# Half of the normalised rows in front of both FFNs computed on GpSimd instead of VectorE

### What does this kernel compute?

```python
def _layernorm(x, axis=-1, eps=1e-05):
    m = jnp.mean(x, axis=axis, keepdims=True)
    v = jnp.var(x, axis=axis, keepdims=True)
    return (x - m) / jnp.sqrt(v + eps)

# in each layer
h = _layernorm(x) * (1 + ca) + sa
x = x + ga * attn(h, ...)
h = _layernorm(x) * (1 + cb) + sb
x = x + gb * ffn(h, ...)
```

### Which lines change?

For odd `q`, VectorE computes tiles 0 and 1 of a chunk and GpSimd tiles 2 and 3. GpSimd starts tile 2 as soon as the reciprocal root is done, and waits for VectorE's two tiles ahead of tile 3; the last instruction on GpSimd then raises the semaphore that TensorE's transposes wait for. A new semaphore, `s_xa`, says that VectorE's half is done. The normalisations with even `q`, in front of the attentions, stay as they were.

```diff
--- before.py
+++ after.py
@@ -648,6 +648,7 @@
         s_xb = sem("output_bias_added")
         s_mv = sem("ln_stats_ready")
         s_rstd = sem("ln_rstd_ready")
+        s_xa = sem("first_half_normed")
         s_xh = sem("normed_ready")
         s_fill = [sem(f"slot_filled{b}") for b in range(len(SLOT_BANK))]
         s_free = [sem(f"slot_drained{b}") for b in range(len(SLOT_BANK))]
@@ -735,6 +736,9 @@
 
         def split_of(q, tc):
             return s_low, nth["lh", q, tc]
+
+        def nth_odd(q, tc):
+            return NCH * (q // 2) + tc + 1
 
         def in_buffer(j, count):
 
@@ -945,6 +949,17 @@
                     pool.wait_ge(s_xh, j - 1)
                 nc.gpsimd.tensor_tensor(rstd[:, j % 2, :], vare[:, :], half[:, :], ALU.pow).then_inc(s_rstd, 1)
 
+            def normed_rest(q, tc):
+                j = nth["nm", q, tc] - 1
+                pool.wait_ge(s_rstd, j + 1)
+                pool.wait_ge(*filled("op", q // 2, tc))
+                for t in (2, 3):
+                    if t == 3:
+                        pool.wait_ge(s_xa, nth_odd(q, tc))
+                    ins = nc.gpsimd.tensor_scalar(xh[:, 1, t, :], x_sb[:, tc * TPC + t, :], mv[:, j % 2, t, 0:1],
+                                                  rstd[:, j % 2, t:t + 1], ALU.subtract, ALU.mult)
+                ins.then_inc(s_xh, 1)
+
             def scale_wo(y):
                 pool.wait_ge(s_mod, y + 1)
                 pool.wait_ge(s_wattn, (128, 208)[y])
@@ -1082,6 +1097,8 @@
                     pace = filled(*it)
                 if it[0] == "st":
                     reciprocal_root(*it[1:])
+                elif it[0] == "nm" and it[1] % 2:
+                    normed_rest(*it[1:])
                 elif it[0] == "ws":
                     low_weights()
                 elif it[0] == "wo":
@@ -1752,9 +1769,11 @@
                 return ins
 
             def normed(q, tc):
-                if ("na", q, tc) not in nth:
+                if q % 2 and ("na", q, tc) not in nth:
+                    normed_two(q, tc, 0).then_inc(s_xa, 1)
+                elif q % 2 == 0:
                     normed_two(q, tc, 0)
-                normed_two(q, tc, 1).then_inc(s_xh, 1)
+                    normed_two(q, tc, 1).then_inc(s_xh, 1)
 
             def low_parts(item):
                 y, tc, side = item[1:]
@@ -1975,7 +1994,7 @@
                 elif it[0] == "st":
                     stats_of(*it[1:])
                 elif it[0] == "na":
-                    normed_two(*it[1:], 0)
+                    normed_two(*it[1:], 0).then_inc(s_xa, 1)
                 elif it[0] == "nm":
                     normed(*it[1:])
                 elif it[0] == "ql":
```

### What did one profiled run look like?

One profiled execution on the slowest core, in us unless ns is written; L12 is line 12 of the kernel. 1 busy time (PEld: TensorE's weight loads), 2 busy tenths in 40 slices (PEclk: granted clock), 3 DMA queues, 4 the chain that ended last, 5 costly groups with the idle time before them and its releaser, 6 DMA issues. The chain is left out here.

```text
span 1533.6 us, 35188 instructions
## 1 busy us (share of the span) xinstructions
PE 1396.2 (91%) x13292; PEld 582.3 (38%) x13292; DVE 1183.6 (77%) x1530; ACT 1037.4 (68%) x2052; POOL 343.9 (22%) x472
## 2 busy tenths in 40 slices
PE   6887898999999998986999999999999999999988
PEld 4443333333333454441333333333333333247764
DVE  6686897898884045888999979997999789627665
ACT  3255676777788741221999989998999889964432
POOL 2401221100000041223140047202200040144234
PEclk9999999999999998996999999999999999999999
DMA  7811120111000003224100200000000000013453
GB/s 225 162 34 40 52 73 27 43 31 35 1 2 2 1 15 70 49 49 109 40 7 12 49 2 7 7 7 6 7 7 7 7 2 2 15 66 98 143 160 116
DMA packets 56867, 68.51 MB, mean 45 GB/s; under 512 B 9819, under 2 KB 52379, under 8 KB 55963
## 3 DMA queue, kind: packets, MB, share of 16 engines
q1 hardware_dynamic: 53635, 57.87, 14.4%
q0 software_dynamic: 3072, 8.39, 1.8%
HBM read 45.26 MB, written 26.74 MB: 47 GB/s over the span
## 5 line engine op out<-in xcount | busy, mean ns | idle before, releaser
L1818 DVE TENSOR_REDUCE mpart<-psum 128x2 f32<-128x1024 f32 (+2 forms) x832 | 913.1, 1155 | 103.1 <-PE psum L1241 84.6
L1546 ACT ACTIVATE probs<-psum 128x512 f32<-128x512 f32 (+3 forms) x1664 | 846.1, 573 | 164.4 <-PE psum L1272 90.6
L1297 PE MATMUL psum<-probs,v_region 128*17 128x256 f32 (+2 forms) x6144 | 492.5, 393 | 11.6 <-ACT out_sb L1561 7.8
L1241 PE MATMUL psum<-key_region,row_region 50*128 50x512 f16 (+3 forms) x1664 | 320.7, 378 | 60.6 <-DVE mpart L1818 45.8
L1272 PE MATMUL psum<-row_region,key_region 52*128 52x512 f16 (+3 forms) x1664 | 348.1, 377 | 18.1 <-ACT probs L1546 13.0
L1272 PEld LDWEIGHTS psum<-row_region,key_region 52*128 52x128 f16 x1664 | 97.6, 93 | 353.4 <-ACT probs L1546 289.8
L1297 PEld LDWEIGHTS psum<-probs,v_region 128*17 128x17 f32 x6144 | 102.6, 95 | 202.3 <-issue 99.9
L1036 POOL TENSOR_SCALAR mp<-mx 128x16 f16<-128x16 f32 x32 | 10.3, 322 | 652.0 <-DVE mx L1829 620.9
L1241 PEld LDWEIGHTS psum<-key_region,row_region 50*128 50x128 f16 x1664 | 94.0, 93 | 164.5 <-DVE mpart L1818 97.2
L1581 ACT ACTIVATE probs<-psum,gate_s 128x512 f32<-128x512 f32 (+1 forms) x24 | 16.4, 682 | 74.4 <-PE psum L1340 74.4
L1840 DVE SCALAR_TENSOR_TENSOR probs<-psum,up_s,probs 128x512 f32<-128x512 f32 (+1 forms) x24 | 17.9, 747 | 52.5 <-PE psum L1349 44.5
(11 more groups left out here) (195 smaller groups left out, 1363.6 us busy)
## 6 DMA issues: line engine op xcount, KB each, us to landing
parts<-key_region SPq DMA_DIRECT2D x32, 256.0 KB, 3.2
key_region<-parts SPq DMA_DIRECT2D x48, 128.0 KB, 4.3
sorted_x<-in_zero SPq DMA_DIRECT2D x46, 128.0 KB, 2.7
key_region<-sorted_x SPq DMA_DIRECT2D x46, 128.0 KB
sorted_y<-key_region SPq DMA_DIRECT2D x46, 128.0 KB
row_region<-parts SPq DMA_DIRECT2D x144, 32.0 KB
key_region<-in_wmod SPq DMA_DIRECT2D x2, 1536.0 KB, 11.8
x_sb<-in_x SPq DMA_DIRECT2D x4, 512.0 KB, 8.4
```

The lines of the kernel that those rows point to most:

```text
L1241: mm = pe.matmul(bank(b + par)[:, 0:w], rows[at, g, hp, r * P:(r + 1) * P], keys[at, g * HP + hp, q * CH:q * CH + w], start=True, stop=not ...
L1297: mm = pe.matmul(psum[32 * h:32 * h + VW, SUM_BANK, lo:hi], v_sb[:, jt, g * HG + h, :], probs[:, (S0[y] + s) % 2, h, lo:hi], start=(jt == ...
L1546: nc.scalar.activation(probs[:, (S0[y] + s) % 2, 2 * hp + par, off:CH], psum[:, e % 3, off:CH], ACT.Exp, scale=SCALES[y]).then_inc(s_p, 1)
L1818: V.tensor_reduce(mpart[:, n % NG, at:at + 2, q:q + 1], psum[:, b:b + 2, 0:w], AX.X, ALU.max).then_inc(drained(*item)[0], 1)
```

### How long did it take before?

| | |
|---|---|
| median of 3 executions | 1524.03 us (1522.69 to 1533.77) |
| profiled execution, its own time | 1535.4 us |
| its span in the trace | 1533.6 us |
| TensorE (PE) busy | 1396.2 us, 91% |
| VectorE (DVE) busy | 1183.6 us, 77% |
| ScalarE (ACT) busy | 1037.4 us, 68% |
| GpSimd (POOL) busy | 343.9 us, 22% |
| mean granted clock of TensorE | 0.973 of full speed |

### Did it help?

Run time went up by 0.77%.

The changed kernel took 1537.98 us (median of 9, 1534.71 to 1549.55), and the kernel before 1526.18 us (median of 9, 1522.05 to 1533.77). The ratio is 1.0077, with a 95% interval from 1.0058 to 1.0095: slower by 11.8 us, where +1 us was predicted, and beyond the range of the prediction (1520 to 1531 us).

A forecast was written before the change was run, and what follows sets the result against it. TensorE was taken to bound the two attentions, sharing that with ScalarE's exponentials and, in layer 0, VectorE's reductions. A 2.5 us loss minus a 1.5 us gain gave +1 us on 1524.0, so 1525 us, range 1520 to 1531 us.

The forecast's parts named there:

- The delay of the transposes in layer 1: Layer 1's attention chunks: with GpSimd the transposes begin 1.1 us later, up to 3.3 us over three chunks.
- queued work: Layer 1's three chunks: ScalarE's and TensorE's queued work takes back part of up to 3.3 us, leaving 2.5 us.
- The sum: Whole kernel: 2.5 us lost in layer 1 minus 1.5 us gained in layer 0, +1 us on 1524.0.
- Nothing waits: Layer 0's attention chunks: GpSimd ends at about 385.8, the transposes come only at 388.68, so no wait for GpSimd.
- The 1.5 us that VectorE's saved time was to give back in layer 0: Layer 0: VectorE loses a 0.72 us piece where TensorE waits 1.46 us; three chunks return up to 2.2, counted 1.5.
- The last chunks: The two last chunks, normalised beside the FFN, have slack or other work around them: zero.
- The way to a slower kernel that the forecast named: All six attention chunks: GpSimd held up, TensorE then ScalarE stalled 2.6 us each, 1540 us; slower by over 1%: 0.03.

### Why was the prediction wrong?

The cause of the measured outcome, 11.8 us slower: in the attention of layer 1, TensorE's next item after a chunk's normalisation is its eight transposes, and they now wait for GpSimd. GpSimd needs 2.57 us for two tiles, VectorE needed 1.38 us for four, so the transposes begin 1.25 us later in each of three chunks, and behind two of the three TensorE's clock falls to 1.2 GHz for 6.8 us, which costs about as much again. With GpSimd computing the two tiles as well, into a buffer that nobody reads, and VectorE's work and signal as before, the kernel took 1527.5 us against 1528.2 before. With the same copies, the second of them waiting for VectorE's tiles and then giving the signal to the transposes, it took 1540.7 us.

- The delay of the transposes in layer 1 was forecast as 1.1 us a chunk, from 1219 ns per GpSimd tile. That was near: 1.25 us. The missing 0.13 us is what the engines take from each other side by side: VectorE's two tiles took 0.90 us where two took 0.74 without GpSimd beside them, GpSimd's 2.57 us where the forecast had 2.44.
- The forecast said that queued work would take some of this back, 2.5 us left of 3.3. This step failed. Of the wait behind the first chunk nothing was taken back: the reciprocal root of the first chunk started 3.74 us later than in the trace of before, that of the second 5.01 us later, 1.27 us more. With the change in layer 1 alone the same step took 161.55 us against 161.67 in the changed kernel, and in the five kernels whose transposes do not wait for GpSimd 160.0 to 160.6. ScalarE, next in the chain, waited 2.73 us for the transposes instead of 1.47. That there is no slack because TensorE and ScalarE hand each other work step by step is argued, not tested.
- The sum had no term for the clock, and this was the larger miss. Behind the second chunk of layer 1 the granted clock was 0.67 over ten microseconds, 1.00 before, and the next root came 2.70 us later (5.01 to 7.71), 1.25 us of wait and about 1.5 us of half clock. TensorE had waited 2.27 us ahead of its transposes there, before only 1.02. At the third chunk the step to the next root was 162.3 us with 6.8 us at half clock; before it was 161.3 us, with 3.4 us of half clock of its own, and 159.5 to 159.7 us in two kernels with the old order and no half clock. In the stage of layer 1's attention, three kernels that let the transposes wait for GpSimd (the change, the change in layer 1 alone, and VectorE's work as before with only the signal moved) had 14, 17 and 21 us at half clock; five that did not had 3 us or none. The Trainium skill, TensorE: Matmul & The Clock Gate, section "HAM oscillation — how this bites in real kernels", tells of a kernel whose matmuls start again at the slow clock after each wait for data. The traces here agree in part, with waits of 2.1 to 2.7 us for a semaphore of another engine: seven of the nine in these three kernels had half clock behind them. The wait of 2.13 us behind the first chunk of the changed kernel had none.
- In layer 0 the forecast reasoned from one place, called it the first chunk, and took it for all three. It was the third. There GpSimd indeed was ready in time. In the second chunk it had three instructions for the maxima ahead of its rows in its list, so the rows started 1.2 us after the root and the transposes 0.84 us later than before, and the clock was 0.66 behind them. "Nothing waits" was read from a chunk where it held. From the second root to the third it took 130.1 to 130.2 us in four kernels without this wait, 130.9 us in two that had it with the clock at full, and 132.7 us in the changed kernel.
- The 1.5 us that VectorE's saved time was to give back in layer 0 did not come, because the forecast took the wrong reduction for the one that is waited for. It set the saved piece, 385.06 to 385.78, where TensorE waits 1.46 us; but that wait ended with a reduction that ran from 383.92 to 385.14, right ahead of the piece. After the change TensorE waited 1.62 us there, since VectorE's first pair, which stands ahead of that reduction, took 0.90 us instead of 0.74, and the saved 0.7 us turned up as VectorE waiting for TensorE. With the change in layer 0 alone the kernel took 1.0031 times the time before (1.0007 to 1.0056), a loss and not a gain.
- The last chunks, forecast as zero, are small: in layer 1 the transposes came 5.44 us after the start of the root instead of 5.00.
- The way to a slower kernel that the forecast named, TensorE and then ScalarE stalled at the chunks, 1540 us, was near to what happened, but the nearness of its number is in part luck. It asked for 2.6 us of stall at all six chunks, by GpSimd being held up. GpSimd was held up at one of the six, by 1.2 us; the waits grew by 1.25 us at three chunks and by 0.84 at a fourth, and the clock made up for much of the rest.

Added up, as an estimate from these traces: 3.8 us of waits and some 3 us of half clock in layer 1, 0.8 and 1.7 us at layer 0's second chunk, 0.4 us at layer 1's last, together 9.7 of the 11.8 us. How much of the rest is the change's doing, and how much the chance of a fall of the clock elsewhere in layer 0, stays open. The step from layer 0's first root to its second took 94.7 us both before and with the change in layer 0 alone, each with 3.4 us at half clock, and 95.5 us in the changed kernel with 6.8 us; other traces have 93.7 us with none and 97.3 us with 10.2 us, whether or not their layer 0 was changed. The step from the third root to the fourth took 159.6 us before, with 6.8 us at half clock, and 162.0 us in the changed kernel, with twice that. Over nine executions of the changed kernel, time and clock go together: 1534.71 us at a mean of 0.971 and 1549.55 us at 0.962.

The way out that the runs showed is in the order, not in the engine: with the transposes one step later in layer 1 the changed kernel took 1.0011 times the time before (0.9991 to 1.0030). That made it no faster than before either. The same shift alone, with VectorE computing all four tiles, took 0.9993 times the time before (0.9970 to 1.0016): TensorE's wait for the rows was gone, but it now waited 1.41 us for the reduction that VectorE does behind them. With GpSimd's help that wait was 0.94 us, so here the saved VectorE time did shorten a wait, by less than these intervals can show. GpSimd worked 20 us more in the trace after the change, and VectorE only 3.9 us less: 16 tiles of 408 ns are 6.5 us, of which VectorE gives some back through its slower tiles.

### What carries over to other kernels?

A piece that moves to an idle engine is priced by when its result is ready, and by the item that stands next on the bounding engine, not by who had time for it. Look at each place on its own: what the new engine has ahead in its list, and whether the consumer already waits there; if it does, every added microsecond arrives in full. Time saved on the old engine counts only if it stands ahead of the instruction that is waited for. And count a longer wait of TensorE more than once, as in this kernel 1.25 us of wait cost 2.7 us where the clock fell behind it; putting the consumer one step later in layer 1 took most of the loss away, from 1.0077 to 1.0011 times the time before.

### What did the runs show of the hardware?

- One subtraction and multiplication with a value per partition, on 128x256 float32, takes 408 ns on VectorE and 1219 to 1224 ns on GpSimd, a factor of 3.0. The Trainium skill, GPSIMD Engine Reference, section "4.1 Engine selection", has elementwise work with one input at roughly line rate on GpSimd and about two times slower than on VectorE with two. The trace differs for this form, one tensor and two values per partition, and the measured 3.0 decides.
- The two engines slow each other a little when both do this operation: four VectorE tiles took 1.61 us beside GpSimd and 1.38 us without it, and GpSimd's two 2.72 us instead of the 2.43 us that they took with VectorE on another operation, the reduction of score blocks. The same page of the Trainium skill, section "8. Key points", says that the two share their SBUF interfaces; the numbers agree with that, and the effect is 0.2 to 0.3 us over four and two tiles.
- At half clock for 6.8 us behind a wait, the kernel lost 1.5 us on top of the wait itself, in a stage where TensorE and ScalarE are both nearly full; in layer 0 it was 1.7 us (132.7 against 130.9 us). Which waits were followed by a fall could not be told from their length: in one trace 2.13 us was not, 2.27 us was, and in layer 0 a wait of 0.87 us was in the changed kernel and was not with the change in layer 0 alone.
